# A fused cross-attention and feed-forward layer: x's keys from raw transposed x beside the context's, the layernorm applied to the key product, tanh in the output stage

**Profiler page.** One profiled execution on the slowest core, in us unless ns is written; L12 is line 12 of the kernel. 1 busy time (PEld: TensorE's weight loads), 2 busy tenths in 40 slices (PEclk: granted clock), 3 DMA queues, 4 the chain that ended last, 5 costly groups with the idle time before them and its releaser, 6 DMA issues.

```text
span 294.3 us, 4302 instructions; the slowest of 8 cores (292.0 to 294.3 us)
## 1 busy us (share of the span) xinstructions
PE 284.8 (97%) x1541; PEld 244.9 (83%) x1541; DVE 176.7 (60%) x340; ACT 173.6 (59%) x286; POOL 207.1 (70%) x117
## 2 busy tenths in 40 slices
PE   7999999999999999999999999999999999999991
PEld 7978999988988988777888878888888888888880
DVE  4355428773584985877462650556765499931565
ACT  4456696467768769897653562556565944436300
POOL 0466085769788799984879406688998999999411
PEclk9999999999999999999999999999999999999997
DMA  6995036540240140453254798489686566765003
GB/s 169 297 325 214 3 72 177 180 126 22 74 143 10 65 143 14 133 152 133 73 181 160 216 320 257 150 181 315 185 253 211 178 195 219 223 218 186 0 19 124
DMA packets 15707, 46.47 MB, mean 158 GB/s; under 512 B 3015, under 2 KB 4295, under 8 KB 15687
## 3 DMA queue, kind: packets, MB, share of 16 engines
q1 hardware_dynamic: 15399, 46.21, 50.4%
q10 hardware_dynamic: 288, 0.00, 0.0%
HBM read 45.12 MB, written 1.08 MB: 157 GB/s over the span
## 4 chain that ended last, share of the span: by engine, by line
PE 77%; ACT 5%; POOL 5%; DMA 4%; DVE 3%; SPq 2%; issue 1%; DVEq 0%; ACTq 0%
PE bank L1154 15%; PE bank L1156 14%; PE bank L1155 14%; PE bank L1160 10%; PE bank L1161 5%; DMA kv_st<-in_w_kv 4%; PE bank L1193 2%; PE bank L1384 2%; PE bank L1398 2%; PE bank L1386 2%; PE bank L1385 2%; PE bank L1399 2%; PE bank L1400 2%; POOL p_lo L772 2%; POOL w_lo L772 2%
## 5 line engine op out<-in xcount | busy, mean ns | idle before, releaser
L772 POOL TENSOR_TENSOR w_lo<-w_st,w_hi 128x1024 fp32r<-128x1024 f32 x55 | 132.7, 2428 | 48.9 <-ACT w_hi L573 48.8
L573 ACT ACTIVATE w_hi<-w_st 128x1024 fp32r<-128x1024 f32 x56 | 58.5, 1053 | 18.9 <-PE bank L1156 15.1
L1160 PE MATMUL bank<-x_parts,w_hi 128*128 128x512 f32 x128 | 45.3, 399 | 0.0
L1161 PE MATMUL bank<-x_parts,w_lo 128*128 128x256 f32 x128 | 35.9, 281 | 0.0
L772 POOL TENSOR_TENSOR p_lo<-t,p_hi 128x512 fp32r<-128x512 f32 x24 | 30.7, 1296 | 4.4 <-ACT p_hi L710 4.3
L1160 PEld LDWEIGHTS bank<-x_parts,w_hi 128*128 128x128 f32 x128 | 24.1, 188 | 6.0
L1154 PE MATMUL bank<-x_parts,w_hi 128*128 128x256 f32 x96 | 27.4, 286 | 0.2 <-DVE k_lo L906 0.2
L1155 PE MATMUL bank<-x_parts,w_hi 128*128 128x256 f32 x96 | 27.1, 282 | 0.0
L1156 PE MATMUL bank<-x_parts,w_lo 128*128 128x256 f32 x96 | 27.1, 282 | 0.0
L999 DVE TENSOR_REDUCE row_max<-bank 128x1 f32<-128x512 f32 x32 | 21.6, 689 | 8.6 <-PE bank L1193 8.2
L1154 PE MATMUL bank<-w_hi,h_hi 128*128 128x512 f32 x64 | 25.0, 391 | 0.0
(11 more groups left out here) (189 smaller groups left out, 714.1 us busy)
## 6 DMA issues: line engine op xcount, KB each, us to landing
w_st<-in_w_down SPq DMA_DIRECT2D x20, 512.0 KB, 4.7
w_st<-in_w_up SPq DMA_DIRECT2D x16, 512.0 KB, 5.0
w_st<-in_w_q SPq DMA_DIRECT2D x12, 512.0 KB, 4.4
w_st<-in_w_o SPq DMA_DIRECT2D x12, 512.0 KB, 3.4
gate_bc<-gate_dram SPq DMA_DIRECT2D x8, 512.0 KB, 7.8
w_st<-in_w_fc SPq DMA_DIRECT2D x4, 512.0 KB, 4.2
kv_st<-in_w_kv SPq DMA_DIRECT2D x4, 384.0 KB, 12.1
w_st<-in_w_kv SPq DMA_DIRECT2D x3, 384.0 KB, 7.5
```

What stands on the lines that cost most here:

```text
L573: copy = lambda o, i_: nc.scalar.activation(o, i_, ACT.Copy)
L772: return nc.gpsimd.tensor_tensor(out_, x32, hi.bitcast(F32), ALU.subtract)
L1160: mm(bank_.rearrange("p (a s) -> p a s", a=2), w, parts, start=first, stop=False)
L1161: return mm(bank_[:, 0:SEQ], wl, parts[:, 0, :], start=False, stop=final)
```

**Starting point.**

| what | value |
|---|---|
| median of 3 runs | 295.65 us (295.55 to 295.7) |
| the profiled execution | 296.27 us, span of its slowest core 294.3 us |
| spans of the 8 cores | 292.0 to 294.3 us |
| granted clock of TensorE, by core | 0.992 to 0.997 |
| busy of the span | PE 97%, POOL 70%, DVE 60%, ACT 59% |

**Task.**

```python
def _layernorm(x, axis=-1, eps=1e-05):
    m = jnp.mean(x, axis=axis, keepdims=True)
    v = jnp.var(x, axis=axis, keepdims=True)
    return (x - m) / jnp.sqrt(v + eps)

# xattn(latents=_layernorm(x), context); H, KV, HD = 16, 4, 96
hidden = concatenate([context, latents], axis=1)
q = latents @ Wq.T
k = hidden @ Wk.T
v = hidden @ Wv.T
scores = einsum('bkgqd,bksd->bkgqs', q, k) / sqrt(HD)
attn = softmax(scores)
out = einsum('bkgqs,bksd->bkgqd', attn, v) @ Wo.T
# layer
x = x + tanh(g_xattn[0]) * xattn(_layernorm(x), ctx_4096)
x = x + tanh(g_ffn[0]) * ffn(_layernorm(x))   # shared relu^2 branch + latent expert branch, layernorm
```

**Patch.** The keys of x are no longer made from the layernormed x but from x as it is loaded. x arrives in six column parts beside the context's; each part is transposed raw (`xT`: 16 transposes in all), split, and put beside the context's part in one operand (`cx_hi`, `cx_lo`), so that a key pass of a chunk has 512 columns, context and x (chunk 0 in two steps of 256). The raw key product is put right afterwards: with r the reciprocal deviation and m the mean of a token, key = r * raw + (-m * r) * (sum of the weight column). The token factors are spread by ScalarE, transposed (`normT`, 4 transposes) and copied to `norm_rows`; the weight sums are added up over the chunks by GpSimd (`key_sums`) and over the partitions by TensorE (`wsumT`, 6 short products riding in `vB`); VectorE applies both to the banks (`fix_keys`). x's values and the queries still use the layernormed x. The steps `kB` go away. Of the 14 filling transposes behind the first keys 4 stay, and tanh of the two gates moves on ScalarE from ahead of the queries to step 6 of the output product.

```diff
-FILL = {"value_hi": 5, "value_lo": 4, "chunk_1": 5}
+FILL = {"chunk_1": 4}
...
+SUM_AFTER = {U_KV + 2: (1, 2), U_KV + 3: (3,), U_KV + 4: (4,), U_KV + 7: (5, 6, 7)}
...
-    for kc in range(KC):
-        s += [("kvA", kc)]
-        s += [("ln1T", 0, half) for half in range(2)] if kc == KC - 2 else []
-    s += [("vB", 0)] + [("kB", t) for t in range(HT)] + [("vB", 1)]
+    s += [("K", 0, "c"), ("K", 0, "x"), ("V", 0)]
+    for kc in range(1, 4):
+        s += [("K", kc, "cx"), ("xT", kc + 1), ("V", kc)]
+    s += [("xT", 5), ("K", 4, "cx"), ("V", 4), ("K", 5, "cx"), ("ln1T", 0, 0), ("ln1T", 0, 1), ("V", 5)]
+    s += [("K", 6, "cx"), ("V", 6), ("ln1T", 1, 0), ("ln1T", 1, 1), ("K", 7, "cx"), ("V", 7), ("normT",)]
+    s += [("vB", 0), ("vB", 1)]
...
-RIDERS = {("vB", 0): {4: ("ln1T", 1, 0), 6: ("ln1T", 1, 1)}, ("q", 0, 2): {2 * n + 1: ("max", 0, n // 2, n % 2) for n in range(4)},
+RIDERS = {("K", 0, "c"): {1: ("xT", 0)}, ("V", 0): {1: ("xT", 1)}, ("vB", 0): {5: ("wsumT",)}, ("q", 0, 2): {2 * n + 1: ("max", 0, n // 2, n % 2) for n in range(4)},
...
-C_PARTS = [(0, 1), (1, 2), (2, 4), (4, 6), (6, 8)]
-C_PART = [n for n, (a, b) in enumerate(C_PARTS) for _ in range(a, b)]
+PARTS = [(0, 1), (1, 2), (2, 3), (3, 4), (4, 6), (6, 8)]
+PART = [n for n, (a, b) in enumerate(PARTS) for _ in range(a, b)]
+LOAD_HALVES = 3
+SUM_N = 32
+TANH_AT = ("o", 6)
...
+        cx_hi = place("cx_hi", [P, KC, 2, SEQ], F32R, r_o + 8 * K)
+        cx_lo = place("cx_lo", [P, KC, 2, SEQ], F32R, r_kv + 16 * K)
+        norm_cols = place("norm_cols", [P, 2 * TT, P], F32, r_o)
+        norm_rows = place("norm_rows", [P, 2, SEQ], F32, r_o + 2 * K)
...
-            def load_x(tt):
-                sp.dma_start(rows[:, tt, :], x_rows[tt]).then_inc(x_loaded[tt], 16)
-            first, _ = unit_dram(0)
-            sp.dma_start(w_st[:, 0, 0:KW], first[:, 0:KW]).then_inc(keys_loaded, 16)
-            load_ctx(0)
-            sp.dma_start(w_st[:, 0, KW:KVW], first[:, KW:KVW]).then_inc(w_loaded[0], 16)
-            load_ctx(1)
-            load_unit(1)
-            load_ctx(2)
-            load_unit(2)
+            def load_x(n):
+                cols = slice(PARTS[n][0] * P, PARTS[n][1] * P)
+                sp.dma_start(rows[:, :, cols], x.rearrange("(t p) d -> p t d", p=P)[:, :, cols]).then_inc(x_loaded[n], 16)
...
+            for u in range(LOAD_HALVES):
+                halves = load_halves(u)
+                if u == 0:
+                    next(halves)
+                load_ctx(u)
+                load_x(u)
+                for _ in halves:
+                    pass
+            load_ctx(3)
+            load_x(3)
             load_unit(3)
-            load_ctx(3)
+            load_ctx(4)
+            load_x(4)
             load_unit(4)
-            load_x(0)
+            load_x(5)
             load_unit(5)
-            load_ctx(4)
+            load_ctx(5)
             load_unit(6)
             load_unit(7)
-            load_x(1)
...
+            def split_raw(n):
+                a, e = PARTS[n]
+                b = when_full(act, ("xT", n))
+                copy(cx_hi[:, a:e, 1, :],
+                     bank[b][:, 0:(e - a) * SEQ].rearrange("p (k s) -> p k s", k=e - a)).then_inc(raw_hi, 1)
...
+            def spread_norm(tt):
+                one = slice(tt, tt + 1)
+                act.wait_ge(sum_ones_ready, 1)
+                nc.scalar.activation(norm_cols[:, tt, :], zeros[:, :], ACT.Identity, bias=shift[:, one],
+                                     scale=rstd[:, one])
+                nc.scalar.activation(norm_cols[:, TT + tt, :], zeros[:, :], ACT.Identity, bias=rstd[:, one],
+                                     scale=rstd[:, one]).then_inc(norm_cols_ready, 1)
...
+                if job[0] == "kA":
+                    b, _ = BANK[job]
+                    act.wait_ge(key_fixed, t + 1)
+                    pair = bank[b][:, :].rearrange("p (c s) -> p c s", c=2)
+                    copy(k_hi[0:HD, t, :, :], pair[0:HD])
+                    copy(k_hi[32 * t:32 * t + 32, 3, :, :], pair[HD:P]).then_inc(kv_hi, 1)
...
-            act.wait_ge(g_loaded, 32)
-            nc.scalar.activation(tg[:, :], tg[:, :], ACT.Tanh).then_inc(tanh_ready, 1)
-            act.preload_act_table_set("natural_log_exp_and_others")
+            for t in range(HT):
+                kv_split(("kA", t), 0)
             for s in READ_STEPS:
                 kind = s[0]
                 for u in SPLITS.get(s, ()) if kind != "up" else ():
                     split_w(u)
-                if kind in ("kB", "vB"):
+                if s == TANH_AT:
+                    act.wait_ge(g_loaded, 32)
+                    nc.scalar.activation(tg[:, :], tg[:, :], ACT.Tanh).then_inc(tanh_ready, 1)
+                    act.preload_act_table_set("natural_log_exp_and_others")
+                if kind == "vB":
...
+            def key_sums(u):
+                if u > 1:
+                    pool.wait_ge(w_summed, u - 1)
+                before = w_st[:, 0, 0:KW] if u == 1 else w_sum[:, :]
+                nc.gpsimd.tensor_tensor(w_sum[:, :], before, stage_of(u)[:, 0:KW], ALU.add).then_inc(w_summed, 1)
...
+                for chunk in SUM_AFTER.get(u, ()):
+                    key_sums(chunk)
...
+            def split_raw(n):
+                a, e = PARTS[n]
+                b = when_full(dve, ("xT", n))
+                dve.wait_ge(raw_hi, n + 1)
+                lo(cx_lo[:, a:e, 1, :], bank[b][:, 0:(e - a) * SEQ].rearrange("p (k s) -> p k s", k=e - a),
+                   cx_hi[:, a:e, 1, :]).then_inc(read[b], 1)
...
+            def fix_keys(t):
+                b = when_full(dve, ("kA", t))
+                raw = bank[b][:, SEQ:2 * SEQ]
+                link(v_.tensor_tensor(raw, raw, norm_rows[:, 1, :], ALU.mult))
+                v_.scalar_tensor_tensor(raw, norm_rows[:, 0, :], key_sum[:, t:t + 1], raw, ALU.mult,
+                                        ALU.add).then_inc(key_fixed, 1)
...
+            b = when_full(dve, ("normT",))
+            v_.tensor_copy(norm_rows[:, :, :], bank[b][:, :].rearrange("p (a s) -> p a s", a=2)).then_inc(read[b], 1)
+            b = when_full(dve, ("wsumT",))
+            v_.tensor_copy(key_sum[:, :], bank[b][:, 0:HT * SUM_N].rearrange("p (t n) -> p t n", t=HT)[:, :, 0]).then_inc(read[b], 1)
+            when_read(dve, ("wsumT",))
+            for t in range(HT):
+                fix_keys(t)
...
+            def transpose_raw(n):
+                b = when_free(("xT", n))
+                pe.wait_ge(x_loaded[n], 16)
+                a, e = PARTS[n]
+                for kc in range(a, e):
+                    for tt in range(TT):
+                        at = ((kc - a) * TT + tt) * P
+                        op = nc.tensor.transpose(bank[b][:, at:at + P], rows[:, tt, kc * P:(kc + 1) * P], ident[:, :])
+                op.then_inc(full[b], 1)
...
+            def transpose_norms():
+                pe.wait_ge(norm_cols_ready, TT)
+                b = when_free(("normT",))
+                for k in range(2 * TT):
+                    op = nc.tensor.transpose(bank[b][:, k * P:(k + 1) * P], norm_cols[:, k, :], ident[:, :])
+                op.then_inc(full[b], 1)
...
+                if kind == "K":
+                    kc, src = s[1:]
+                    first, final = kc == 0, kc == KC - 1
+                    wh, wl = split_slot(True, U_KV + kc), split_slot(False, U_KV + kc)
+                    if kc == 1:
+                        keep_busy(NBANK - 1, FILL["chunk_1"])
+                    half = {"c": slice(0, SEQ), "x": slice(SEQ, 2 * SEQ), "cx": slice(0, 2 * SEQ)}[src]
+                    for part, (wp, cp) in enumerate(((wh, cx_hi), (wh, cx_lo), (wl, cx_hi))):
+                        if part == 0 and "c" in src:
+                            pe.wait_ge(c_hi_done, PART[kc] + 1)
+                            if first:
+                                pe.wait_ge(keys_hi, 1)
+                            elif U_KV + kc in KEYS_FIRST:
+                                pe.wait_ge(key_cols_hi, kc)
+                            else:
+                                pe.wait_ge(w_hi_done, kc + 1)
+                        if part == 0 and "x" in src:
+                            pe.wait_ge(raw_hi, PART[kc] + 1)
+                        if part == 1 and "c" in src:
+                            pe.wait_ge(c_ready, PART[kc] + 1)
+                        if part == 1 and "x" in src:
+                            when_read(pe, ("xT", PART[kc]))
+                        if part == 2 and U_KV + kc in LO_DVE:
+                            pe.wait_ge(keys_lo, kc + 1)
+                        elif part == 2:
+                            pe.wait_ge(key_cols_lo, kc - 1)
+                        moving = cp[:, kc].rearrange("p a s -> p (a s)")[:, half]
+                        for t in range(HT):
+                            op = mm(bank[BANK["kA", t][0]][:, half], wp[:, t * P:(t + 1) * P], moving,
```

(184 more changed lines are left out.)

142 lines of the change are left out of this document (52 added, 90 removed).

**After the run.** The edit cost 0.68% of the run time.

The changed kernel takes 297.69 us (297.47 to 297.8) against 295.67 us: a ratio of 1.0068, 95% interval 1.005 to 1.0085, slower by 2.0 us. 294.9 us had been forecast. On another chip the ratio was 1.0047 (1.0019 to 1.0075).

The account below looks back on a forecast made before the run. TensorE was taken as the bound, so only the 41.3 us ahead of the first query product counted: 37.6 us of work plus 2.95 us of remaining gaps gave 40.55 us, 0.75 us less, hence 294.9 us (range 293.7 to 296.4).

Parts of the forecast that it names:

- The term for the gaps: TensorE ahead of the first query product: 6.0 us of fills, gaps and late operands, of which 2.95 us would be left.
- late operands: TensorE ahead of the queries: 2.3 us taken away, since a chunk now holds 3.2 us of work while loads keep pace.
- the wait ahead of the queries: TensorE just before the first query product: an idle 0.25 us was taken away.
- The term for the ten fills: TensorE ahead of the queries: dropping ten transposes whose results nobody reads was to save 1.1 us.
- the first wait on x: TensorE ahead of the queries: 0.6 us added for waiting until x is there.
- The price of a transpose: TensorE ahead of the queries: 0.11 us each, so 20 added transposes cost 2.2 us.
- all added work: TensorE ahead of the queries: 2.2 us of transposes and 0.4 us for weight sums; work grows to 37.6 us.
- the passes of 512 columns: Key products on TensorE: columns stay the same, the wider passes save perhaps 0.3 us.
- fixing the keys on VectorE: VectorE behind the raw keys: should end before the first score maxima need them.
- tanh: ScalarE in the output stage: with its two table loads it fits 3.19 us of waiting and costs nothing there.
- The other side: Raw parts of x pass through just when TensorE wants them; gaps stay, only fills go: about 297.4 us; chance of slower 0.18.

**Why the prediction was wrong.**

The forecast was 0.75 us less; the kernel became 2.0 us slower.

**The main cause.** The change gives TensorE, which sets the time, 2.9 us more work ahead of the queries (20 transposes at 0.11 us, 0.67 us for the weight sums), and the gaps that this work was to fill were smaller. In the two profiled executions the average core began the queries 0.68 us later (45.17 us, before 44.48), of the 0.98 us by which its span grew. With 25 idle transposes, 2.8 us of TensorE work, put into the kernel before and no keys moved, it took 1.0042 (1.0021 to 1.0062) of its time, its average core 1.49 us more: about half of added work comes out. The change itself took 1.0047 (1.0019 to 1.0075) on the same chip, its average core 1.23 us more, and 1.0068 in the first measurement. The moved keys do fill gaps: from the second weight chunk to the queries all eight cores took 34.57 to 34.59 us without a wait, before 34.24 to 36.36 us. But without the work that the change brings into this stretch (16 transposes and the sums, less x's keys of the first chunk, about 1.4 us) these are 33.2 us, so the kernel before had, by this estimate, gaps of 1.9 us on the average core and 3.2 us on the slowest. Moving x's keys one chunk later, which put the start of the second chunk back to 9.4 us, left the ratio at 1.0044: the start alone isn't the cause.

**The term for the gaps was read from one core, the slowest.** The prediction counted 6.0 us of fills (transposes whose results nobody reads), gaps and late operands, and took away 2.3 us for late operands and 0.25 us for the wait ahead of the queries. On that core this was about right: from the second chunk to the queries it went from 36.36 to 34.57 us. But the seven others had taken 34.24 to 35.27 us, and the average gain was 0.53 us. The late operands had made that core the slowest of that execution; the others had smaller gaps to give. This is the step that failed first.

**The term for the ten fills, 1.1 us, is nothing.** With only the fills reduced in the kernel before, the ratio was 0.9995 (0.9982 to 1.0008): TensorE stood still instead. Fills that stand in front of a wait aren't work that can be saved.

**The start.** By the prediction's terms the second chunk was to begin 1.0 us later: 1.04 us for x's keys of the first chunk, 0.44 us for four transposes, 0.6 us for the first wait on x, less the 1.1 us of the fills. On average it was 1.21 us, 9.39 to 10.60 us, but by other parts. Instead of the fills TensorE has stops: on a core whose x came in time some 0.9 us in the first chunk, because x's first parts go from TensorE over ScalarE and VectorE and back just when they are wanted (x's first keys began 0.28 us late, their next groups 0.17 and 0.10 us late), and because ScalarE splits the second chunk's weights only behind the copy of x's second part (0.38 us, on all eight cores). On the slowest core the second chunk began at 12.76 us: TensorE stood still for 0.95 us for x's first part, then its 256-column products kept starting 0.21 us apart until 10.5 us, where the other cores had come down to 0.12 us by 8 us. Since no gap is left behind it, such a delay goes whole into the time: the slowest core lay 1.66 us above the average of the eight, before 1.15 us on the same chip. That the kernel before would have taken up part of such a delay isn't shown: with the 25 idle transposes in it, one core began its second chunk at 12.75 us, because TensorE waited 2.36 us for split weights, and was the slowest too (298.9 us, the others 293.4 to 295.9 us). The changed kernel with fills in front of the wait on x had no low rate past 8 us on any core, and was still at 1.0058, so the rate is not the main cause, and its share of the slowest core was not isolated.

**What was sized right.** The price of a transpose (0.11 us) and nearly that of all added work (2.6 us forecast, 2.9 us measured); the passes of 512 columns save next to nothing (0.3 us forecast); the wait of 0.25 us ahead of the queries went, fixing the keys on VectorE delayed nothing behind it (80.74 us from the queries to the output product, before 80.84), and tanh fitted the idle time of ScalarE with 0.38 us to spare. On the very core whose rows were read the queries began at 45.53 us, before 45.93: 0.4 us earlier, where 0.75 us were forecast. But another core is now the slowest, 47.35 us, which had been the fastest at 43.72 us.

**What was not foreseen.** At the very end VectorE's last step starts 0.46 us behind the reciprocal deviation that it waits for, before 0.10 us. This 0.36 us is there, within 0.02 us, on all eight cores of all five executions profiled with the changed program or one made from it, and on none of the three with the program before. Timeline of POOL and DVE, kernel after, core 4:

```profile
291.01 0.27 POOL L912 TENSOR_SCALAR rstd<-newt,rstd 128x1 f32<-128x1 f32 x1
...
291.74 1.42 DVE L1257 SCALAR_TENSOR_TENSOR y<-y,rstd,rows 128x512 f32<-128x512 f32 x2 [0.46 <-DVE y L1252]
```

Kernel before, core 5:

```profile
289.99 0.26 POOL L824 TENSOR_SCALAR rstd<-newt,rstd 128x1 f32<-128x1 f32 x1
...
290.36 1.41 DVE L1144 SCALAR_TENSOR_TENSOR y<-y,rstd,rows 128x512 f32<-128x512 f32 x2
```

The instructions there are the same in both. Why they start later stays open; it is about a third of what the average core lost. The up product also took longer, by weights whose low part came late from GpSimd: over 45.21 us, the least on any core, the average core lay 0.19 us in the first profile of the changed kernel, 0.90 us in the second, and 0.48 to 0.81 us in the three kernels made from it; with the kernel before it was nothing, with fewer fills 0.39 us, with the 25 transposes 0.09 us. So it isn't the change's alone, but it is more with the changed program, and why remains open. The 25 transposes cost nearly as much as the change with neither of these two, so the near equality of 1.0042 and 1.0047 doesn't mean that the added work alone makes up the change's time: where the stretches were compared directly, it is 0.68 of 0.98 us.

**The other side.** The way named in which the kernel could become slower gave 297.4 us, near the measured 297.69 us, but by gaps that stay. Its mechanism, each raw part of x passing through transpose, ScalarE and VectorE just when TensorE wants it, is what the first chunk shows, with some 0.9 us. From the second chunk on the gaps went, and it was the added work, the start of the slowest core, the last step and late weights in the up product that made up the rest. That the number came out near is in good part luck.

**What to carry to other kernels.**

Before work is moved into gaps, size the gaps on every core, not on the slowest: its gaps are what made it the slowest, and the others can't give them. Take fills in front of a wait as worth nothing, set the added work against what is left, and count each added transpose on the engine that bounds in full. A first chunk has nothing ahead of it to hide a chain of transpose, copy and split, so let no weight that is wanted next wait behind it. When all gaps are filled, any delay of the first loads goes straight through, and the slowest of eight cores shows it.

**What the runs showed of the hardware.**

- TensorE can run at the low rate early in the program, and for longer on one core than on another: at 9.82 us on the slowest core three products of 256 columns take 0.64 us, 0.213 us each, which is 256 columns at 1.2 GHz; from 11.09 us on two of 384 columns take 0.36 us, near 2.4 GHz. The granted clock of the profile reads 1.00 in this stretch (the 1.00 behind the bracket in the row below), so here only the spacing shows it. The core had stood still for 0.95 us up to 7.22 us. It isn't so each time: in the second profile of the changed kernel one core with 0.91 us of standing still kept the low rate to 10.4 us, and two that had waited 0.7 and 0.9 us for the same operand were at the full rate by 9 us. The Trainium skill, "TensorE: Matmul & The Clock Gate", Part 1, What's actually happening, says that "the default state is throttled, and activity releases the throttle"; the first three products of this core agree, 0.26 us apart from 4.64 us, while on core 3 of the same execution the first three, from 4.53 us, took 0.44 us together. PE alone by stretches, kernel after, core 4 (stretch, length, busy us and instructions, granted clock, DMA share, GB/s):

```profile
9.00:10.00 1.00, 1.00 (x6) 1.00 0.97 274
```

- A transpose of 128x128 float32 among fp32r products costs 0.07 to 0.10 us (0.14 us for two, 0.35 us for four, 0.9 us for nine), and the first product behind a group 0.08 us more.
- The 128 KB of x's first part, in rows of 512 bytes, let TensorE wait on two cores of one execution, for 0.64 and 0.95 us, and not on the others: its first transposes began at 5.33 to 7.22 us. With 34.57 to 34.59 us from the second chunk to the queries on all eight, nothing took this spread up.
